# Second attention stage started inside the dense layers' last chunk, in one program with them

### What does this kernel compute?

```python
x = x + cross_attention(layernorm(x), ctx)          # 16 heads of 128
h = relu(layernorm(x) @ W1.T + b1)                  # 512 -> 1024
h = relu(h @ W2.T + b2)                             # 1024 -> 1024
x = x + h @ W3.T + b3                               # 1024 -> 512
q = rope(layernorm(x) @ Wq, pos)                    # 32 heads of 16, per sequence of 128 rows
k, v = rope(ctx @ Wk, pos), ctx @ Wv
x = x + softmax(q @ k.T / 4) @ v @ Wout + bout
x = x + gated_mlp(layernorm(x)) + product_key_experts(layernorm(x))
```

### Which lines change?

The second attention is no longer a block of its own. Its functions are called from the program of the dense layers, in the last chunk, after the work of each hidden tile: the loads, the split of the query and key weights, the tables, the layer norm and transposition of tiles 0 and 1, their query products, the keys of tile 0 and its rotation. Its tiles get places in SBUF that the dense layers no longer use. Semaphores of the first attention are cleared by GpSimd and used again, and the clearing and the barrier between the two stages are gone. In the last chunk, the residual rows 2 and 3 are loaded to x_in instead of waiting for the store of rows 0 and 1. The one-tile-at-a-time statistics use bn_stats on VectorE and add and pow on GpSimd in place of the batched ones with their Newton steps. The diff, cut:

```diff
+    def kept_in(j, last):
+        return x_in[j % 2] if last and j >= 2 else res[j % 2]
+    def kept_there(c, j, last):
+        if last and j >= 2:
+            return S[f"x_loaded{j % 2}"], 16 * (2 * NC + 1)
+        return S[f"res_loaded{j % 2}"], 16 * (2 * c + j // 2 + 1)
...
-        step(NC - 1, last=True)
+        for j in range(TPC):
+            load_res(NC - 1, j, last=True)
+        ahead["loads"](sp)
+        for j in range(TPC):
+            store(NC - 1, j, last=True)
...
     def tensor(pe, ahead):
...
+                if last:
+                    ahead["tensor"](pe, m)
             output(c, KH - 1, first)
...
+    def hidden_made(engine, layer, m):
+        engine.wait_ge(S["h_made"], hid(NC - 1, layer, m))
+    def relu_read(engine, m):
+        engine.wait_ge(S["relu_ready"], hid(NC - 1, 1, m))
+    def outputs_added(engine):
+        engine.wait_ge(S["y_added"], NB)
+    def attention_over(engine):
+        engine.wait_ge(S["y_made"], KH)
+        engine.wait_ge(S["h_hi"], hid(1, 0, 0))
+        engine.wait_ge(S["h_lo"], hid(1, 0, 0))
+        engine.wait_ge(S["b3_loaded"], 16)
...
+    TILES = [slice(t, t + 1) for t in range(4)] + [slice(t, t + 4) for t in (4, 8, 12)]
...
+    def load_weights(sp, n):
+        if n > 0:
+            sp.wait_ge(S["w_cut"], n)
+        sp.dma_start(stage[:], (wq, wkv, wo)[n].rearrange("(k p) w -> p k w", p=P)).then_inc(S["w_staged"], 16)
+    def loads_ahead(sp):
+        load_weights(sp, 0)
+        sp.dma_start(pos_sb[:], pos.rearrange("(b p) c -> p b c", p=P)).then_inc(S["pos_loaded"], 16)
+        free_to_use(sp)
+        over["hidden_made"](sp, 0, 7)
+        load_ctx(sp, 0)
+        load_weights(sp, 1)
+        over["hidden_made"](sp, 1, 2)
+        for i in range(4):
+            load_x(sp, i)
+        load_weights(sp, 2)
+        over["hidden_made"](sp, 1, 3)
+        load_x(sp, 4)
+        over["hidden_made"](sp, 1, 4)
+        load_x(sp, 5)
+        over["hidden_made"](sp, 1, 7)
+        sp.dma_start(bor[:], bo).then_inc(S["bo_loaded"], 16)
...
+    def root(pool, s):
+        pool.wait_ge(*at("stats_ready", s))
+        pool.tensor_tensor(ln_t[:], mv[:, 1:2], constants[:, 0:1], ALU.add).then_inc(S["ln_eps"], 1)
+        pool.wait_ge(*at("ln_eps", s))
+        pool.tensor_tensor(mv[:, 1:2], ln_t[:], constants[:, 1:2], ALU.pow).then_inc(S["ln_ready"], 1)
...
+    def gpsimd_ahead(pool):
+        over["attention_over"](pool)
+        for numbers in over["semaphores"]:
+            pool.sem_clear(numbers)
+        pool.sem_inc(S["cleared"], 1)
+        for i, value in enumerate((EPS, -0.5)):
+            pool.memset(constants[:, i:i + 1], value).then_inc(S["set"], 1)
+        for i, value in enumerate((0.0, 1.0, 0.0)):
+            pool.memset(ones[:, i * D:(i + 1) * D], value).then_inc(S["pads_set"], 1)
+        split_ctx(pool, 0)
+        over["hidden_made"](pool, 1, 1)
+        pool.memset(roped[0][:], 0.0).then_inc(S["pads_set"], 1)
+        pool.memset(roped[1][:], -1.0).then_inc(S["pads_set"], 1)
+        pool.wait_ge(S["set"], 2)
+        for t in range(2):
+            root(pool, t)
+        by_cosine(pool, 0, 0)
+        by_cosine(pool, 0, 1)
+        root(pool, 2)
+        over["hidden_made"](pool, 1, 7)
+        pool.memset(v_sb[:], 0.0).then_inc(S["pads_set"], 1)
...
+    def x_bank(s):
+        return {0: 6, 1: 7}.get(s, 4) if isinstance(s, int) else 4
...
+    def tensor_ahead(pe, m):
+        if m == 3:
+            free_to_use(pe)
+            turn_x(pe, 0)
+        if m == 4:
+            queries(pe, 0)
+            keys(pe, 0)
+        if m == 5:
+            turn_x(pe, 1)
+        if m == 6:
+            queries(pe, 1)
+        if m == 7:
+            over["relu_read"](pe, 6)
+            turn_q(pe, 0, 0)
...
+    def tensor(pe):
...
+        turn_k(pe, 0, 0)
+        turn_q(pe, 0, 1)
+        over["relu_read"](pe, 7)
+        turn_k(pe, 0, 1)
+        over["outputs_added"](pe)
+        score(pe, 0, 0)
+        values(pe, 0)
+        turn_m(pe, 0, 0)
+        score(pe, 0, 1)
+        turn_x(pe, 2)
+        all_steps(pe, step)
...
+    def scalar_ahead(act, layer, m):
+        if layer == 0 and m == 7:
+            free_to_use(act)
+            cut_hi(act, 0)
+        if layer == 1 and m == 0:
+            ctx_hi(act, 0)
+        if layer == 1 and m == 1:
             act.wait_ge(S["a_turn"], 1)
             act.activation(ang[:, 2, :], ang[:, 0, :], ACT.Sin).then_inc(S["a_turn"], 1)
             act.activation(ang[:, 3, :], ang[:, 1, :], ACT.Sin).then_inc(S["a_turn"], 1)
+            cut_hi(act, 1)
+        if layer == 1 and m == 3:
+            x_hi(act, 0)
+        if layer == 1 and m == 4:
+            copy_qk(act, 0, 0)
+            copy_qk(act, 0, 1)
+        if layer == 1 and m == 5:
+            x_hi(act, 1)
+        if layer == 1 and m == 6:
+            copy_qk(act, 1, 0)
...
+    def scalar(act):
...
+        turned_in(act, 0, 0, 0)
+        turned_in(act, 0, 1, 0)
+        turned_in(act, 0, 0, 1)
+        turned_in(act, 0, 1, 1)
+        cut_hi(act, 2)
+        copy_v(act, 0)
+        maxima_in(act, 0, 0)
+        ctx_hi(act, 1)
+        x_hi(act, 2)
+        all_steps(act, step)
...
+    def cut_lo(dve, n):
+        hi, lo = (w[:].rearrange("p k w -> p (k w)") for w in (wqp, wkvp)[n])
+        dve.wait_ge(S["w_hi"], n + 1)
+        dve.tensor_tensor(lo, stage[:], hi, ALU.subtract).then_inc(S["w_cut"], 1)
...
+    def statistics(dve, s):
+        if isinstance(s, int):
+            for i in {0: (0,), 1: (1,), 2: (2,), 3: (3,), 4: (4,), 5: (5, 6)}.get(s, ()):
                 dve.wait_ge(S[f"x_loaded{i}"], 16)
-                norm_statistics(dve, then, AHEAD[i], x_all, bn, mv, ln, ln_t)
+        then(dve, dve.bn_stats(bn[:], x_of(s)))
+        dve.bn_aggr(mv[:], bn[:]).then_inc(S["stats_ready"], 1)
+    def layer_norm(dve, s):
+        if there(s - 1):
+            dve.wait_ge(*at("xT_turned", s - 1))
+        dve.wait_ge(*at("ln_ready", s))
+        dve.tensor_scalar(xn[:], x_of(s), mv[:, 0:1], mv[:, 1:2], ALU.subtract, ALU.mult).then_inc(S["xn_ready"], 1)
...
+    def vector_ahead(dve, layer, m):
+        if layer == 0 and m == 7:
+            free_to_use(dve)
+            chain[0] = 0
+            cut_lo(dve, 0)
+        if layer == 1 and m == 0:
+            angles(dve)
+        if layer == 1 and m == 1:
+            tables(dve)
+            cut_lo(dve, 1)
+            copy_cosines(dve, 0)
+        if layer == 1 and m == 2:
+            statistics(dve, 0)
+            layer_norm(dve, 0)
+            statistics(dve, 1)
+        if layer == 1 and m == 3:
+            x_lo(dve, 0)
+            layer_norm(dve, 1)
+            statistics(dve, 2)
+        if layer == 1 and m == 4:
+            by_sine(dve, 0, 0)
+            by_sine(dve, 0, 1)
+        if layer == 1 and m == 5:
+            x_lo(dve, 1)
+            dve.wait_ge(S["pads_set"], 5)
+            rope(dve, 0, 0)
+            rope(dve, 0, 1)
+        if layer == 1 and m == 6:
+            copy_cosines(dve, 1)
+            layer_norm(dve, 2)
+            statistics(dve, 3)
+    def vector(dve):
...
+            if there(s + 3):
+                layer_norm(dve, s + 3)
+            if there(s + 4):
+                statistics(dve, s + 4)
...
+        by_sine(dve, 1, 0)
+        maxima(dve, 0, 0)
+        maxima(dve, 0, 1)
+        all_steps(dve, step)
...
+        free = [s for n, s in done.items() if not n.rstrip("012345").endswith(("loaded", "staged", "stored"))]
+        over["semaphores"] = ranges_of([s.num for s in free])
+        for s in free:
+            nc.release_semaphore(s)
+            stage_sems.remove(s)
+        ahead2, programs2 = l1_attention(place, sem, bank, four_banks[:], ident, over, x2, a["ctxT"], a["pos"], a["wq1"], a["wkv"],
+                                         a["wo1"], a["bo"], x3)
...
-        stage_ends()
-        with ExitStack() as c:
-            l1_attention(nc, holds(c), sem, bank, four_banks[:], ident, x2, a["ctxT"], a["pos"], a["wq1"], a["wkv"], a["wo1"], a["bo"], x3)
         stage_ends()
```

More of the change, by code:

```diff
@@ L897, in finish @@
                     load_res(c, j + 2, first)
[L899 to L905, removed]
         sp.wait_ge(A["stored"], 16 * NB)
@@ L1059, in step @@
                         split_hi(act, i)
+                if last:
+                    ahead["scalar"](act, 0, m)
             for m in range(KH):
@@ L1064, in step @@
                         split_hi(act, i)
+                if last:
+                    ahead["scalar"](act, 1, m)
                 if not last and m in (2, 6):
@@ L1117, in step @@
                     add_y(c - 1, m - 2)
+                if last:
+                    ahead["vector"](dve, 0, m)
             for m in range(KH):
@@ L1128, in step @@
                     split_x_lo(dve, c + 1, m // 2)
+                if last:
+                    ahead["vector"](dve, 1, m)
         step(0, first=True)
@@ L1169, in l1_attention @@
[L1169 to L1181, removed]
@@ new lines, in l1_attention @@
```

(316 more changed lines are left out.)

650 lines of the change are left out of this document (169 added, 481 removed).

### Where does the old version spend its time?

How to read it: one execution, slowest core, us unless ns; L and a number is a source line. 1 busy time by engine, 2 the same in 40 slices (tenths; PEclk the granted TensorE clock), 3 DMA queues, 4 the chain that set the end, 5 groups by cost and what they waited for, 6 DMA issues and landing times. The chain is left out here.

```text
span 2178.5 us, 33626 instructions
## 1 busy us (share of the span) xinstructions
PE 2020.0 (93%) x12656; PEld 1656.1 (76%) x12656; DVE 1308.4 (60%) x2287; ACT 795.8 (37%) x2370; POOL 564.1 (26%) x523
## 2 busy tenths in 40 slices
PE   6999999999999999999981899999288999999998
PEld 5888888888888878888871677776267888778777
DVE  5555555755555652433314677676458788877887
ACT  5555555655555522111101444554133221222121
POOL 3222223312233234101004132232112133332331
PEclk9999999999999999999995899999689999999999
DMA  6000000210111021101104000000311355455445
GB/s 239 26 7 5 5 7 15 78 32 24 49 51 54 28 86 49 59 24 34 39 14 160 6 23 19 17 22 18 122 39 39 131 190 163 155 176 189 167 151 193
DMA packets 77970, 158.27 MB, mean 73 GB/s; under 512 B 8768, under 2 KB 31040, under 8 KB 77888
## 3 DMA queue, kind: packets, MB, share of 16 engines
q0 software_dynamic: 24528, 90.19, 12.3%
q1 hardware_dynamic: 53360, 67.02, 9.3%
HBM read 140.41 MB, written 16.78 MB: 72 GB/s over the span
## 5 line engine op out<-in xcount | busy, mean ns | idle before, releaser
L48 PE MATMUL four_banks<-xT_all,m_w_hi 128*128 (+1 forms) x1024 | 321.3, 395 | 1.1 <-PEq L1722 1.1
L48 PEld LDWEIGHTS four_banks<-xT_all,m_w_hi 128*128 128x128 f32 x1024 | 192.1, 188 | 46.8 <-issue 1.4
L2068 POOL DMA_INDIRECT ring<-in_table,x_row x128 | 124.1, 969 | 326.0 <-DVE y_all L2168 279.4
L48 PE MATMUL four_banks<-xT_all,m_w_lo 128*128 (+1 forms) x512 | 202.3, 395 | 0.0
L1100 DVE TENSOR_SCALAR f_relu<-bank,f_b 128x512 f32<-128x512 f32 x64 | 48.0, 750 | 192.1 <-ACT f_h_hi L1047 192.1
L511 ACT ACTIVATE prob<-four_banks,mx,rms 128x128 f32<-128x128 f32 x256 | 114.0, 462 | 92.4 <-DVE mx L645 92.4
L1047 ACT ACTIVATE f_h_hi<-bank,f_b 128x512 fp32r<-128x512 f32 x64 | 44.1, 690 | 282.3 <-PE bank L48 282.3
L289 POOL TENSOR_TENSOR rms<-ssq,constants 128x8 f32<-128x8 f32 x64 | 13.2, 206 | 436.4 <-ACT junk L496 264.3
L2158 DVE SCALAR_TENSOR_TENSOR x_junk<-x_in,y_ln,ring 128x512 bf16<-128x512 f32 x128 | 119.4, 967 | 9.7 <-DMA ring<-in_table,x_row 8.5
L1636 DVE TENSOR_REDUCE l_roped<-four_banks 128x16 f32<-128x2048 f32 x32 | 73.4, 2293 | 75.7 <-PE four_banks L1375 75.5
L48 PEld LDWEIGHTS four_banks<-xT_all,m_w_lo 128*128 128x128 f32 x512 | 96.1, 188 | 23.1
(11 more groups left out here) (297 smaller groups left out, 5358.9 us busy)
## 6 DMA issues: line engine op xcount, KB each, us to landing
f_stage<-in_w POOLq DMA_DIRECT2D x14, 512.0 KB, 4.1
ctx_in<-in_ctxT SPq DMA_DIRECT2D x32, 128.0 KB, 2.5
x_in<-in_x SPq DMA_DIRECT2D x16, 256.0 KB, 2.6
x<-xres SPq DMA_DIRECT2D x16, 256.0 KB, 2.0
f_x_in<-x SPq DMA_DIRECT2D x16, 256.0 KB, 2.7
f_res<-x SPq DMA_DIRECT2D x16, 256.0 KB, 2.7
x<-f_res SPq DMA_DIRECT2D x16, 256.0 KB, 2.1
x<-l_res SPq DMA_DIRECT2D x16, 256.0 KB, 2.1
```

The source lines that it names most:

```text
L48: mm = pe.matmul(out, st, mv, start=first and n == 0, stop=last and n == len(terms) - 1)
L2068: pool.indirect_dma_start(ring[:, slot, :], None, table, bass.IndirectOffsetOnAxis(ap=row[:, tile_of(g), k:k + 1], axis=0)).then_inc(S[f"g ...
```

### What were the times without the change?

| | before |
|---|---|
| median of the runs | 2184.77 us |
| profiled execution: time, span | 2180.29 us, 2178.5 us |
| PE busy in the span | 2020.0 us (93%) |
| DVE / ACT / POOL busy | 1308.4 / 795.8 / 564.1 us |
| mean granted TensorE clock, as a share of full speed | 0.969 |
| PE busy in 950 to 975 us (dense layers) | 25.00 of 25 us |
| PE busy in 1150 to 1175 us | 1.12 of 25 us, DMA engines 0.89 busy |
| PE busy in 1400 to 1425 us (second attention) | 25.00 of 25 us |

### What did the forecast say?

TensorE was taken to bound the kernel on both sides of a hole between the stages; its 87 us were to become 21 of work plus 12 of idleness, 33, a gain of 54, giving 2130 us, range 2119 to 2146.

### Faster or slower?

Faster: a run takes 2.3% less time than it did.

| | before | after |
|---|---|---|
| median | 2182.6 us (2176.45 to 2185.9, 4 runs) | 2130.93 us (2129.85 to 2134.1, 4 runs) |
| ratio of the times | | 0.9767, 95% interval 0.9748 to 0.9786 |
| profiled execution: time, span | 2180.29, 2178.5 us | 2134.1, 2132.3 us |
| mean granted TensorE clock | 0.969 | 0.975 |
| first additions of the last chunk, its last output product being over | 1138.15 us | 1154.20 us |

The kernel became 51.7 us faster, 2.3%. These are the same stretches of the kernel after as in rows 1: the last chunk, the first steps of the attention, its full pipeline.

A forecast was written before the change was run, and what follows sets the result against it.

The forecast's parts named there:

- The time and its direction: Whole kernel: 2130 us, range 2119 to 2146; faster by over 0.5% at 0.96, within 0.5% and slower at 0.02 each.
- two terms of the sum: Between the stages: some 8 us of products inserted in the last chunk, and 12 us of TensorE idleness behind it.
- Where the time lies: From last output product to full attention pipeline: 87 us become 21 of full-clock work plus 12 of idleness, a gain of 54.
- Work under the last chunk: Last dense chunk: splits, tables and rotation fit on the little-busy side engines; some 8 us of products inserted at full clock.
- Idleness behind the chunk: Behind the last output product: four additions, two 2.29 us maxima and exponentials stand in TensorE's way, 12 us of idleness.
- The other sum, by the first maxima: Start of attention: first maxima move from 1208.5 to 1151, some 13 us behind 1138 (8 + 3 + 1 to 2), gaining 57.
- The statistics: Attention loop: one tile's statistics come to VectorE and two small operations to GpSimd; both have room, nothing counted.
- the two sums: Gap between the stages: gain of 54 us by TensorE's work and idleness, or 57 us by the first maxima's start.
- The residual rows: Last chunk's end: rows 2 and 3 added only by 1149, within the hole before the first transposition; no separate gain given.
- The strongest way to the other side: Attention steps: new statistics in VectorE's order make 16 steps wait 3.5 us each, taking back 56 us, about 2187 us.

### Why was the prediction right, and which of its steps were not?

The main cause of the gain is that the attention's preparation was taken out of the open, where TensorE stood idle or ran at half clock, and done under matmuls of the dense layers. Of 51 us it carries 29: with the preparation's computing put back behind the last chunk the kernel took 2148.35 us, with its loads put back too 2160.05 us, against 2130.93 us with the whole change and 2181.84 us before (12 runs beside these). Of the other 21.8 us, 6.7 are the residual rows and 9.5 the statistics, each put alone into the kernel before; 5.6 us were not taken apart.

- **The time and its direction.** Forecast were 2130 us, with 2119 to 2146 as the range; it took 2130.93 us. That the two agree to 1 us is in part luck: the forecast was a gain of 54 us from 2184.77 us, where the gain was 51.7 us from 2182.6 us, and two terms of the sum erred in opposite ways.
- **Where the time lies.** The prediction put it in 87 us between the last output product and the full pipeline, of which 33 were to be left: 21 us of work at full clock and 12 of idleness. In the trace after, the last maxima come 53.9 us sooner (1467.7 instead of 1521.6), so 33.1 of the 87 us are left. This step held, but the 33 us lie otherwise than forecast: half of them inside the chunk.
- **Work under the last chunk: mis-sized.** The chunk was to grow by 8 us. Counted from the first addition of the third chunk's rows, its first additions came after 77.65 us before and 94.12 after, 16.5 us more. The inserted products are 8.7 us of it, as forecast: with the query weights loaded early the chunk was 10.0 us longer than before the change, 1.3 us of which are waiting. The other 7.8 us are a wait of 5.1 us, and products at half clock behind it (13 start in 5.7 us, 0.43 us apart instead of 0.23, about 2.7 us). The prediction looked for neither. It reasoned that VectorE and ScalarE, busy for 14.94 and 6.21 of 67.5 us, have room. Room in busy time says nothing of an operation that stands in an engine's order and waits for a load: here the 1 MB of query weights, asked for 8 us before its data, held VectorE for 10.5 us, the hidden layer's lo part behind it was late, and TensorE waited and then worked at a granted clock of 0.50 for almost 6 us. With that load moved ahead the kernel took 2124.85 us, 6.1 us less. The Trainium skill, "TensorE: Matmul & The Clock Gate", section "Wait — 56ns, not 53.3ns?", gives 426.7 ns from start to start for 512 columns at 1.2 GHz; the trace agrees, with 0.43 us behind the wait. At 2.4 GHz the page gives 215.7 ns; the trace has about 0.23 us, and that is the figure that counts here.
- **Idleness behind the chunk: mis-sized the other way.** 12 us were put there. In the trace after, the point that corresponds to the end of the 87 us (1225 less 53.9) is 1171.1. From the chunk's first additions to it TensorE is idle for 5.0 us:

```profile
1154.20:1171.00 16.80, 11.81 (x167) 9.45 (x165) 12.69 (x17) 10.42 (x13) 8.22 (x6) 0.95 0.41 141
```

The maxima cost it 0.8 us, the four additions 1.3 and the next tile's rotary additions 2.2; transpositions and the value product run beside the additions and maxima. The 5.0 us here and the 7.8 us lost in the chunk make 12.8 us, where the prediction had 12 in one place: the two steps cancel. The other sum, by the first maxima, had no such term. They came at 1158.0 and not at 1151, and the gain by them was 50.5 us and not 57.

- **The statistics.** They were counted as nothing, since both engines have room in the loop. In the loop that held: TensorE is busy for 237.19 of 237.2 us. What was missed is the start, where the batch of 14 tiles held VectorE for 12 us right before the first maxima. The kernel before with the statistics by tile alone was 9.5 us faster, and its first maxima came 8.8 us sooner: 5.2 us as the batch no longer held them up when the scores were ready, 3.6 us as GpSimd's subtraction for the output weights had moved away from VectorE's rotary additions. The total still came out, since the two sums were made from the whole gap, which holds both.
- **The residual rows** were seen, additions of rows 2 and 3 only by 1149. Alone they give 6.7 us (2175.1 us).
- **The strongest way to the other side**, 3.5 us of waiting in each of 16 steps, did not come: the first and last maxima lie 309.7 us apart after the change and 313.1 us before.

### What carries over to other kernels?

At a boundary between stages, look at when the first product of the next stage could start and list what it waits for; each load and each small chain can go under the matmuls of the stage before, where side engines are mostly idle. Place such work by when its data arrive, not by free busy time: an engine takes its instructions in order, and one early wait for a load (here 10.5 us on VectorE) holds everything behind it that the dense stage needs. A batched preparation for later tiles that stands in front of the first tile's work delays it once, here by 5.2 of the batch's 12 us, as the scores were not ready sooner; spread it tile by tile. And when one part of a change is tried alone, look at what else its waits have moved before the whole difference is put down to it.

### What did the runs show of the hardware that was not expected?

The subtraction that makes a lo part of 128x2048 takes 4.50 us on GpSimd in the kernel before and 2.29 us on VectorE after. The Trainium skill, "GPSIMD Engine Reference", section "Elementwise — side-by-side cycle accounting", has 4497 and 2293 ns for a tensor_tensor add, and the trace agrees. What the move saves is more than the difference. In the kernel before, timeline of VectorE and of GpSimd:

```profile
1175.03 2.80 DVE L1590 COPY l_cos<-l_ang 128x128 f32<-128x128 f32 x1 [2.31 <-ACT l_ang L1553]
...
1191.01 4.98 DVE L1631 TENSOR_TENSOR l_roped<-l_rotA,l_rotB 128x512 f32<-128x512 f32 x2
```

```profile
1173.25 4.50 POOL L1257 TENSOR_TENSOR l_wkv_lo<-l_stage,l_wkv_hi 128x2048 fp32r<-128x2048 f32 x1 [6.64 <-ACT l_wkv_hi L1546]
...
1190.16 4.68 POOL L1257 TENSOR_TENSOR l_wo_lo<-l_stage,l_wo_hi 128x2048 fp32r<-128x2048 f32 x1
```

The copy of the cosines, 0.22 us in the kernel after, took 2.80 us and ended at 1177.8, as GpSimd's subtraction did; two rotary additions, 1.28 us after, took 4.98, and the first of them ended 0.55 us behind GpSimd's subtraction. The "GPSIMD Engine Reference" of the Trainium skill says in "Specifications" that the SBUF interfaces are shared with VectorE, with contention when a VectorE instruction has two SBUF inputs or is in a 2-port mode; the additions have two, and the trace agrees with that for them. With the statistics by tile alone the additions met no subtraction, but a scaling of the angles of 128x128, 0.23 us elsewhere, took 4.50 us beside the one for the key and value weights. How much of the unsplit 5.6 us such meetings make was not tried.

With the kernel unchanged behind the attention, the stretch from its last maxima to the end took 656.9 us in the profile before and 664.6 us in the one after, but 658.8 us with the early load and 655.3 us with the statistics alone. That spread of 9 us in the last stage is as large as some of the terms above, and is why single profiles gave 46 us of gain where the medians gave 51.7.
